# First group's spectra: twelve of sixteen frequencies loaded during the products, the rest on two queues

### What is the reference?

```python
xc = jnp.transpose(x, (0, 2, 1))
h = jax.nn.relu(_bn(_conv1d(xc, conv1_w, 0), bn1_g, bn1_b, bn1_m, bn1_v))
h = _bn(_conv1d(h, conv2_w, 8), bn2_g, bn2_b, bn2_m, bn2_v)     # 17 taps
x_conv = jnp.transpose(jax.nn.relu(h + xc), (0, 2, 1))
x_nmp = jnp.einsum('bnm,bmd->bnd', A, jax.nn.relu(x @ w_msg.T + b_msg))
gi = jnp.concatenate([x_conv, x_nmp], axis=-1) @ w_ih.T + b_ih
gh = x @ w_hh.T + b_hh                                          # then the GRU gates
...
```

### What does the change do?

The two buffers of the spectra get 8 KB per partition of their own, at the place of the raw `w_ih` pieces. After the store of frequency 13, SyncE waits until those pieces are split and frequencies 0 to 11 are stored, and issues eight loads (two halves j, four windows w) of 24 partitions each. The other 8 partitions of each window follow when all is stored: four loads for j = 0 on SyncE's queue, four for j = 1 on ScalarE's. Each half has one semaphore, so both of its parities wait for all of its eight loads. Other tensors move to other addresses.

```diff
+EARLY_FREQS = 12
...
+    SPECTRA_IN = WORK + 8192
+    SPECTRA_BYTES = 2 * WINDOWS * D * 4
...
-    rest[-1] = (rest[-1][0], Memory.VECTORS)
+    rest[-1:] = [(rest[-1][0], Memory.SPECTRA_IN), (Memory.SPECTRA_IN + 2 * Memory.SPECTRA_BYTES, Memory.VECTORS)]
...
-        yf = [sb(f"spectra_in_{j}", [ROWS, 2 * WINDOWS, D]) for j in range(2)]
+        spectra_in = Memory(nc, [(Memory.SPECTRA_IN, Memory.SPECTRA_IN + 2 * Memory.SPECTRA_BYTES)])
+        yf = [spectra_in(f"gl_spectra_in_{j}", [ROWS, 2 * WINDOWS, D]) for j in range(2)]
...
-        s_yf_first = [[sem(f"first_spectra_loaded_{j}_{v}") for v in range(WINDOWS)] for j in range(2)]
+        s_yf_first = [sem(f"first_spectra_loaded_{j}") for j in range(2)]
...
+        def load_first_spectra(queue, j, freqs):
+
+            spectrum = products_f[bass.ts(j, 2)].rearrange("b (v w) f r o -> w (f r) (b v) o", v=WINDOWS)
+            rows_ = slice(2 * freqs.start, 2 * freqs.stop)
+            for w in range(NODE_WINDOWS // WINDOWS):
+                to = w * FREQ_ROWS
+                queue.dma_start(yf[j][to + rows_.start:to + rows_.stop], spectrum[w, rows_]).then_inc(s_yf_first[j], 16)
...
-                if m == 0:
-                    for v in range(WINDOWS):
-                        sp.dma_start(yf[j][:, v::WINDOWS, :], spectrum[:, v::WINDOWS, :]).then_inc(s_yf_first[j][v], 16)
-                else:
-                    sp.dma_start(yf[j][:], spectrum).then_inc(s_yf[j], 16)
+                sp.dma_start(yf[j][:], spectrum).then_inc(s_yf[j], 16)
...
+                if f == EARLY_FREQS + 1:
+
+                    sp.wait_ge(s_wl, split_after[W_HH + 3] + 1)
+                    for i in range(Y_BUFFERS):
+                        sp.wait_ge(stored[i], 16 * len(range(i, EARLY_FREQS, Y_BUFFERS)))
+                    for j in range(2):
+                        load_first_spectra(sp, j, slice(0, EARLY_FREQS))
...
-            for j in range(2):
-                load_spectra(0, j)
+            load_first_spectra(sp, 0, slice(EARLY_FREQS, FREQS))
             load_adj(1)
...
-                    act.wait_ge(s_yf_first[j][v], 16)
+                    act.wait_ge(s_yf_first[j], 16 * 2 * (NODE_WINDOWS // WINDOWS))
...
             neighbours_high(0)
+            for i in range(Y_BUFFERS):
+                act.wait_ge(stored[i], 16 * len(range(i, FREQS, Y_BUFFERS)))
+            load_first_spectra(act, 1, slice(EARLY_FREQS, FREQS))
             first_spectra_high(0)
             first_spectra_high(1)
```

### What did one profiled run look like?

The page is one execution under the profiler, slowest core; times in us unless marked ns, Lnnn a source line. Parts: engine busy times, 40 slices in busy tenths (PEclk is TensorE's granted clock), DMA queues, the critical chain, the costliest instruction groups (busy, mean ns, idle before and its releaser), DMA issues.

```text
span 281.1 us, 4038 instructions; the slowest of 8 cores (277.4 to 281.1 us)
## 1 busy us (share of the span) xinstructions
PE 262.6 (93%) x1454; PEld 228.2 (81%) x1454; DVE 196.4 (70%) x418; ACT 146.5 (52%) x263; POOL 74.8 (27%) x94
## 2 busy tenths in 40 slices
PE   8689999999999999999999999999999999999930
PEld 8589999997888888876888878888887888888920
DVE  0975555553447675964945789668999859974993
ACT  2457777765438664626747332845344672224352
POOL 2321111101567354010000035100191100560462
PEclk9999999999999999999999999999999999999996
DMA  5764444103778652275400040310500300013004
GB/s 124 223 167 132 131 134 131 37 2 66 226 232 236 167 170 91 78 189 151 133 17 0 20 131 0 97 55 0 151 2 0 112 2 1 0 41 74 1 0 149
DMA packets 17816, 25.82 MB, mean 92 GB/s; under 512 B 1924, under 2 KB 11780, under 8 KB 17796
## 3 DMA queue, kind: packets, MB, share of 16 engines
q1 hardware_dynamic: 17796, 25.57, 31.9%
HBM read 19.27 MB, written 6.29 MB: 91 GB/s over the span
## 4 chain that ended last, share of the span: by engine, by line
PE 68%; DVE 13%; DMA 6%; ACT 4%; issue 4%; POOL 2%; SPq 1%; POOLq 0%; DVEq 0%; ACTq 0%
PE gl_gate L1381 21%; PE gl_work L1381 11%; PE gl_gate L1419 10%; PE gl_work L395 6%; PE gl_work L410 4%; PE gl_work L1419 3%; PE gl_gate L395 3%; DMA gl_spectra_in<-products_f 2%; PE gl_gate L385 2%; DMA x<-xT 2%; PE gl_work L385 1%; PE gl_work L1463 1%; DMA tr_bn<-bn 1%; DVE gl_u L1258 1%; DVE gl_x L1335 1%
## 5 line engine op out<-in xcount | busy, mean ns | idle before, releaser
L652 POOL TENSOR_TENSOR hf_low<-spectra,hf_high 128x512 fp32r<-128x512 f32 x14 | 19.3, 1382 | 27.6 <-ACT hf_high L843 27.5
L822 POOL TENSOR_TENSOR gl_rstd<-gl_moments,gl_eps 128x4 f32<-128x4 f32 (+1 forms) x5 | 2.1, 428 | 85.2 <-DVE gl_moments L1270 85.2
L395 PE MATMUL gl_work<-tr_tap_dft,tr_taps 128*128 128x224 f32 x96 | 21.3, 357 | 0.0
L287 POOL TENSOR_TENSOR tr_x_low<-tr_x,tr_x_high 128x512 fp32r<-128x512 f32 x8 | 10.5, 1311 | 36.4 <-ACT tr_x_high L294 36.4
L328 DVE TENSOR_TENSOR taps_spectrum_low<-gl_work,taps_spectrum_high 128x448 fp32r<-128x448 f32 x24 | 15.0, 624 | 4.7 <-ACT taps_spectrum_high L299 3.6
L395 PEld LDWEIGHTS gl_work<-tr_tap_dft,tr_taps 128*128 128x128 f32 x96 | 17.2, 189 | 1.0 <-DVE taps_spectrum_low L328 0.6
L1381 PE MATMUL gl_gate<-x_high,w_hh_high 128*128 128x512 f32 (+1 forms) x46 | 17.9, 388 | 0.0
L1381 PE MATMUL gl_gate<-gl_nmp_high,w_ih_high 128*128 128x512 f32 (+1 forms) x46 | 17.8, 386 | 0.0
L1381 PE MATMUL gl_gate<-x_low,w_hh_high 128*128 128x512 f32 (+1 forms) x46 | 17.6, 382 | 0.0
L1381 PE MATMUL gl_gate<-x_high,w_hh_low 128*128 128x512 f32 (+1 forms) x46 | 17.5, 381 | 0.0
L1381 PE MATMUL gl_gate<-gl_xc_high,w_ih_high 128*128 128x512 f32 (+1 forms) x46 | 17.5, 380 | 0.0
(11 more groups left out here) (308 smaller groups left out, 822.2 us busy)
## 6 DMA issues: line engine op xcount, KB each, us to landing
products_f<-yf_out SPq DMA_DIRECT2D x16, 256.0 KB, 2.4
tr_taps<-taps SPq DMA_DIRECT2D x6, 640.0 KB, 4.1
gl_spectra_in<-products_f SPq DMA_DIRECT2D x6, 512.0 KB, 4.3
tr_x<-xT SPq DMA_DIRECT2D x8, 256.0 KB, 4.4
x<-xT SPq DMA_DIRECT2D x4, 512.0 KB, 4.9
w_ih_raw<-w_ihT SPq DMA_DIRECT2D x4, 384.0 KB, 4.4
out<-gl_res SPq DMA_DIRECT2D x3, 512.0 KB, 3.3
adj<-adjT SPq DMA_DIRECT2D x4, 256.0 KB, 5.9
```

Of the source, the lines that this page charges most:

```text
L287: pool.tensor_tensor(xp[q % 2][1][:], x[q % 2][:], xp[q % 2][0][:].bitcast(F32), ALU.subtract).then_inc(s_xl, 1)
L395: mm = nc.tensor.matmul(transformed(g)[:, rows], taps_in[q % 2][:, g - groups(q)[0], k * P:(k + 1) * P], tdft[:], start=True, stop=True)
L652: engine.tensor_tensor(hf[f % 2][1], spectra[:, :, 2 * f:2 * f + 2, :], hf[f % 2][0].bitcast(F32), ALU.subtract).then_inc(done, 1)
```

### What were the times without the change?

| | |
|---|---|
| median of 3 runs | 285.16 us |
| profiled execution, its own time | 282.92 us |
| its span (slowest core) | 281.1 us |
| PE busy | 262.6 us, 93% of the span |
| DVE / ACT / POOL busy | 196.4 / 146.5 / 74.8 us |
| share of the chain that ended last | PE 68%, DVE 13%, DMA 6% |
| of it, DMA gl_spectra_in<-products_f | 2% |

### What was predicted before the run?

TensorE was taken to set the time, almost without a gap except for waits on the first group's spectra. Removing nearly all of these gave 285.16 less 0.9, 284.3 us, with 283.2 to 285.6 eight times in ten.

### Faster or slower?

The kernel now needs 1.1% more time.

The changed kernel took 287.57 us (median) against 285.0 for the kernel before: ratio 1.0111, 95% interval 1.0082 to 1.0140. On a second chip it took 286.78 against 283.31: 1.0126 (1.0080 to 1.0172). The profiled execution took 286.13 us.

The account below looks back on a forecast made before the run.

Parts of the forecast that it names:

- when the late transfers land: After the last store: four small transfers per queue, 0.47 us an issue; the fourth starts near 120.4, lands near 123.4.
- way out: At the transform's start: both halves wait for all eight small transfers; if landing takes 5 us, TensorE waits 2: 286.3 us.
- two stalls of 0.26 and 0.59 us: Inside the inverse transform: waits for spectra, with slower matmuls behind, about 1.0 us on the path; 0.0 to 0.2 left.
- The early loads fit beside the products: During the thirteenth and fourteenth products: transfer engines busy only 0.12 of the time at 44 GB/s, so 768 KB fit.
- issuing them held up the next store but not the last one: At the products' stores: eight issues of at most 0.47 us, 3.8 us, delay the next store by some tenths, not the last.
- the path runs on unbroken behind the transform: Behind the stalls: TensorE runs on for some 20 us, so the 0.9 us gain should be kept to the end.

### Why was the prediction wrong?

**Main cause.** The forecast was 284.3 us (283.2 to 285.6), 0.9 less than before; 287.57 were measured, 2.6 more. The first half of the spectra came too late. Its late rows (the last four of the 16 frequencies, loaded after the last store) went out on SyncE's queue while those of the second half went out on ScalarE's, in transfers of only 8 partitions each, and the load of the next adjacency followed right behind on SyncE's. So the first half was at hand 6.2 us after the first late issue (mean of the cores), where the kernel before had its first quarter after 3.0. TensorE, which needed it sooner, stalled at the first inverse transform by 0.6 to 2.2 us on all eight cores, where before two cores stalled by at most 0.85. Shown by undoing this order of the late transfers: with all eight on one queue, first half first, and the early loads and new places kept, the first half was at hand after 3.7 to 3.8 us and the kernel level with before: 283.77 against 283.25 us (ratio 1.0015) with SyncE's queue, 283.08 against 283.25 (0.9999) with ScalarE's, where the changed kernel was at 1.011 and 1.013. These runs also moved the adjacency's load back, to 3.2 to 4.1 us after the first late issue from 1.7 to 2.1, so how much of the delay is the second queue's and how much the adjacency's stays open.

**The step that failed: when the late transfers land.** The prediction took the fourth small transfer of each queue to land as the last store had, 2.96 us after its issue, near 123.4, or 4.4 us after the first issue. It priced each queue as if nothing else were under way. For a queue alone that was enough (3.7 to 3.8 us measured); with two queues and the adjacency behind them it was 6.2 us in the mean and 6.4 on the slowest core. It named this way out ("if these take 5 us to land, TensorE waits 2 us"), but the 286.3 us that it gave for it lay outside its range. Of the 2.4 us between 6.2 and 3.8, 1.3 are in the pieces themselves: the last one of the first half ended 3.98 us after the first late issue instead of 2.65. The other 1.1 passed between that end and ScalarE's start (2.19 us instead of 1.12), at the end of which, on core 6, almost only the adjacency's pieces moved.

Widening the same transfers of 32 KB from 8 to 16 partitions (with half of the late values left out), still on two queues and with the adjacency right behind, made the first half ready after 4.3 us, with a ratio of 1.0013, on a chip where the changed kernel itself wasn't run. So two queues alone don't bring the loss, and neither do 8 partitions on one queue. Of a second queue the Trainium skill, "DMA: Bandwidth & Descriptors", section "Issuing engines are not separate DMA queues", says: transfers started by different engines run on the same 16 transfer engines and interleave, and a second issuing engine saves only issue time. The runs agree that it gains nothing: 6.2 us with two queues, 3.8 with one. The same page of the Trainium skill, section "Why a DMA increments its semaphore by 16 and not by 1", says that a transfer uses the largest count of engines up to 16 that divides the slowest dimension of both sides, which makes 8 for 8 partitions and 16 for 16. The packets on ScalarE's queue agree with these counts: beside the 128 pieces of 1 KB there are 32 small ones for four transfers with 8 partitions and 64 with 16, which is 8 and 16 for each transfer. Which engines they were no run shows.

**What was left out: the clock behind a stall.** In that way out, a TensorE idle for 2 us was priced at those 2 us. On core 6 the granted clock fell from 1.00 to 0.60 over the next 4 us, the transform's matmuls started 0.43 us apart instead of 0.23, and 1.71 us came on top of 2.37. Three of the eight cores of the profiled run paid this (1, 3 and 6), and three (0, 5 and 6) on the second chip. It is part of the loss of 2.6 to 3.5 us; how large a part, no run separates.

**The gain was mis-sized too.** The forecast took 0.9 us off the whole time, from two stalls of 0.26 and 0.59 us on the page and two slower matmuls behind them. A page shows the slowest core of one execution: in that profile six of eight cores had no stall there. On another chip four cores of the same kernel had one, of up to 1.5 us, but the kernel with no stall on any core (all late transfers on ScalarE's queue) still came out at 0.9999 (0.9969 to 1.0030). A gain of 0.9 us is at the edge of that interval; it could not be shown.

**What was right.** The early loads fit beside the products: the transfer engines were busy for 0.39 of the time between 108 and 114 us instead of 0.12, and TensorE stayed busy. As forecast, issuing them held up the next store but not the last one: the fifteenth goes out only when the eight loads are out (115.19 us on core 6), 0.7 us later in the mean, and the sixteenth 2.7 us after the last product matmuls, as before. The stores then landed later, which the forecast didn't have: the late transfers begin 5.4 to 5.5 us after these matmuls instead of 5.0 to 5.1 (means of eight cores, two chips). The early loads alone cost little: with the four whole loads of the kernel before behind them the ratio was 1.0024 (1.0001 to 1.0047). That the path runs on unbroken behind the transform held as well, but carried a loss instead of a gain: core 6 lost 4.08 us between its last products and the end of the transform, and its whole span grew from 280.0 to 284.3 us.

### What carries over to other kernels?

Put what is needed first on the queue first, and alone: spread over two queues, the two halves here were ready together, later than both on one queue. Look at what is issued right behind an urgent load as well; here the adjacency's pieces were under way before the late rows had landed. Count partitions as well as bytes when a load is cut up, as with the late rows, a quarter of the bytes on 8 partitions at a time, the whole first half was at hand only 6.4 us after the first issue on core 6, where full loads of 128 partitions had taken 4.2 (issued at 119.16, second part begun at 123.40). Before pricing a stall from the page, look at the same wait on all cores.

### What did the runs show of the hardware that was not expected?

On core 6 a piece of 1 KB on ScalarE's queue took 110 ns in the mean with two queues on transfers of 8 partitions, 61 ns with one queue, and 51 ns with two queues and 16 partitions. And the time from the last piece to ScalarE's start was no constant: 2.19 us (mean of the cores) in the first case with the adjacency's load close behind, 1.02 in the second, and 0.57 in the third, where the adjacency's load is as close behind.

The half clock after a stall did not come on every core: cores 2 and 5 of the profiled run waited 2.1 and 2.0 us and kept 1.00. The length of the wait alone doesn't decide it: on the second chip core 0 fell to 0.59 (127 to 131 us) behind a stall of 1.81 us, and core 4 kept 1.00 behind one of 2.43. The runs don't say what does.

In the first profile of the changed kernel the granted clock stood below 1.00 in the products on six of the eight cores (0.91 to 0.95 from 60 to 100 us on cores 2 to 7), with TensorE busy, before the early loads begin. Core 4:

```profile
60.00:100.00 40.00, 39.47 (x183) 33.28 (x182) 21.93 (x63) 22.68 (x43) 18.53 (x23) 0.91 0.53 163
```

On the second chip it was 1.00 there, with a ratio no smaller (1.0126), so the change alone doesn't bring it, and the loss doesn't need it.
